# A metaformer block on eight cores: one PSUM bank per head for both score products, the first pair handled head by head

### Which function is being tuned?

```python
# x: (8, 16, 16, 96) float32
def conv_part(x, qkv_w, dwx_w, dwx_b, dw_w, dw_b, pw_w, pw_b):   # heads 8, windows 4x4, d = 12
    xc = mean of x over each of the 16 windows                   # 16 coarse tokens
    q, k, v = xc @ qkv_w.T by head
    attn = q @ k.T * d**-0.5
    indices = top 4 windows of attn for each window and head
    xo = softmax(attn) @ v
    Q, K, V = x @ qkv_w.T by head, by window
    # each token attends to the 64 tokens of the 4 chosen windows
    yo = softmax(Q @ K[indices].T * d**-0.5) @ V[indices]
    xn = dwconv3x3(repeat(xo, 4, 4), dwx_w, dwx_b)
    z = dwconv3x3(0.5 * xn + 0.5 * yo, dw_w, dw_b)
    return z @ pw_w.T + pw_b

def ffn_part(t, gate_w, gate_b, w1, b1, w2, b2):                 # 4 experts, top 2, hidden 384
    masked = top-2 of softmax(t @ gate_w + gate_b), made to sum to 1
    y[e] = gelu(t @ w1[e] + b1[e]) @ w2[e] + b2[e]
    return sum over e of masked[e] * y[e]

x = x + conv_part(layernorm(x), ...)
out = x + ffn_part(layernorm(x), ...)
```

### What was edited?

- Each head has one bank for both of its score products, in the order 0, 1, 4, 5, 2, 3, 6, 7. The banks of the later stages are renumbered to fit.
- Pair 0 is taken head by head: two maxima, two subtractions, two second products.
- In TensorE's queue the copy products of the coarse result (L794, L795) stand between the two halves of pair 2's subtraction, and the first weighing between the halves of pair 3's.
- VectorE's three memsets at L497 to L499 stand behind the maxima. The mean of the pointwise weights moves from ScalarE (L378) to VectorE, behind the maxima, as bn_stats and bn_aggr.
- GpSimd splits the first expert's weights ahead of the tap weights (L306) instead of behind them.
- In the head, VectorE copies the pooled sums before the second low-weight subtraction, and takes `t_lo` after `qbd`. One more warm-up product of 512 columns follows the wait for `rstd`.

```diff
--- before
+++ after
...
-        pw_part, pw_mid = sb("pw_part", [C + 1, C]), sb("pw_mid", [C + 1, COLS])
+        pw_stats, pw_mid = sb("pw_stats", [C + 1, 6]), sb("pw_mid", [C + 1, COLS + 1])
...
-        SCORE_A, SCORE_B, PV = (0, 1, 4, 5, 2, 3, 6, 7), (0, 1, 4, 5, 0, 1, 2, 3), (7, 4)
+        SCORES, REPLICA, PV = (0, 1, 4, 5, 2, 3, 6, 7), 0, (1, 4)
...
-        CONV, ZMAP = (0, 1), (COARSE, 3)
-        XT2, GATE, UP = (6, 7), 0, (2, 3, 4, 5)
-
-        Y = [(0, 0), (1, 1), (6, 6), (7, UP[0])]
+        CONV, ZMAP = (6, 7), (2, 3)
+        XT2, GATE, UP = (0, 1), 6, (2, 3, 4, 5)
+
+        Y = [(6, 6), (7, 7), (0, 0), (1, UP[0])]
...
+            def split_up(e):
+                some = slice(HCH * e, HCH * e + HCH)
+                nc.gpsimd.tensor_copy(w1_hi[:, some, :], w1_sb[:, some, :]).then_inc(w1_split, 1)
+                pool.wait_ge(w1_split, e + 1)
+                nc.gpsimd.tensor_tensor(w1_lo[:, some, :], w1_sb[:, some, :], w1_hi[:, some, :].bitcast(F32), ALU.subtract).then_inc(w1_parts, 1)
+
+            pool.wait_ge(w1_in, 16)
+            split_up(0)
             pool.wait_ge(small_in, 16)
             pool.wait_ge(pw_mean_done, 1)
             nc.gpsimd.tensor_scalar(pw_mid[:, 0:C], pw_sb, pw_mid[:, AT_MEAN:COLS], None, ALU.subtract).then_inc(pw_centred, 1)
             pool.wait_ge(pw_centred, 1)
             pool.wait_ge(pw_column, 1)
             for n, k in enumerate(PE_TAPS):
-                nc.gpsimd.tensor_scalar(tap_w[:, n, :], pw_mid[0:C, :], small_sb[0:C, S_DW + k:S_DW + k + 1], None,
+                nc.gpsimd.tensor_scalar(tap_w[:, n, :], pw_mid[0:C, 0:COLS], small_sb[0:C, S_DW + k:S_DW + k + 1], None,
                                         ALU.mult).then_inc(taps_ready, 1)
 
-            pool.wait_ge(w1_in, 16)
-            for e in range(EXPERTS):
-                some = slice(HCH * e, HCH * e + HCH)
-                nc.gpsimd.tensor_copy(w1_hi[:, some, :], w1_sb[:, some, :]).then_inc(w1_split, 1)
-                pool.wait_ge(w1_split, e + 1)
-                nc.gpsimd.tensor_tensor(w1_lo[:, some, :], w1_sb[:, some, :], w1_hi[:, some, :].bitcast(F32), ALU.subtract).then_inc(w1_parts, 1)
+            for e in range(1, EXPERTS):
+                split_up(e)
...
-            act.wait_ge(small_in, 16)
-            nc.scalar.activation(pw_part[:, :], pw_sb, ACT.Copy, scale=1.0 / C, accum_out=pw_mid[:, AT_MEAN:COLS]).then_inc(pw_mean_done, 1)
             for h in range(HEADS - 2):
                 exps(h)
...
             low_weights(1, 1)
-            low_weights(0, 2)
             dve.wait_ge(pool_psum, CHUNKS)
             nc.vector.tensor_copy(pooled[:, :], bank(POOLED)[0:C, 0:NWIN]).then_inc(pooled_done, 1)
-
-            dve.wait_ge(t_split, CHUNKS)
-            nc.vector.tensor_tensor(by_chunk(t_lo), turned, by_chunk(t_hi).bitcast(F32), ALU.subtract).then_inc(t_parts, 1)
+            low_weights(0, 2)
 
             dve.wait_ge(qc_psum, 1)
             dve.wait_ge(ind_in, 16)
             nc.vector.tensor_tensor(qbd[0:C, :, :], bank(COARSE)[0:C, 0:NWIN].unsqueeze(1).to_broadcast([C, HEADS, NWIN]),
                                     own_rows.unsqueeze(2).to_broadcast([C, HEADS, NWIN]), ALU.mult).then_inc(qbd_done, 1)
+            dve.wait_ge(t_split, CHUNKS)
+            nc.vector.tensor_tensor(by_chunk(t_lo), turned, by_chunk(t_hi).bitcast(F32), ALU.subtract).then_inc(t_parts, 1)
 
...
+
+            def maxima(h, heads):
+                dve.wait_ge(a_psum, h + heads)
+                some = ps[:, SCORES[h]:SCORES[h] + heads, :].rearrange("p b (c k) -> p (b c) k", c=CHUNKS)
+                nc.vector.tensor_reduce(row_max[:, h:h + heads, :].rearrange("p h c -> p (h c)"), some, AX.X, ALU.max).then_inc(a_max, heads)
+
+            maxima(0, 1)
+            maxima(1, 1)
+            for t in range(1, PAIRS):
+                maxima(2 * t, 2)
+            dve.wait_ge(small_in, 16)
+            nc.vector.bn_stats(pw_stats[:, :], pw_sb).then_inc(pw_stats_done, 1)
+            dve.wait_ge(pw_stats_done, 1)
+            nc.vector.bn_aggr(pw_mid[:, AT_MEAN:AT_MEAN + 2], pw_stats[:, :]).then_inc(pw_mean_done, 1)
+
+            dve.wait_ge(rep_psum, 1)
+            dve.wait_ge(upc_in, 16)
+            dve.wait_ge(upb_in, 16)
+            nc.vector.tensor_tensor(up_a[:, :], bank(REPLICA)[:, 0:C], upc_sb[:, U_W:U_W + C], ALU.mult).then_inc(up_a_done, 1)
+            rows = slice(0, TAPS_B * NWIN)
+            nc.vector.tensor_tensor(upb_sb[rows, B_W:B_W + C], bank(REPLICA)[rows, P:P + C], upb_sb[rows, B_W:B_W + C],
+                                    ALU.mult).then_inc(up_a_done, 1)
             nc.vector.memset(z_mid[:, :, :], 0.0).then_inc(z_zero, 1)
             nc.vector.memset(z_left[:, :, :], 0.0).then_inc(z_zero, 1)
             nc.vector.memset(g_prob[:, :, :], -1.0).then_inc(g_set, 1)
-
-            def maxima(h, heads):
...
-            for t in range(PAIRS):
-                maxima(2 * t, 2)
-
-            dve.wait_ge(rep_psum, 1)
-            dve.wait_ge(upc_in, 16)
-            dve.wait_ge(upb_in, 16)
-            nc.vector.tensor_tensor(up_a[:, :], bank(COARSE)[:, 0:C], upc_sb[:, U_W:U_W + C], ALU.mult).then_inc(up_a_done, 1)
-            rows = slice(0, TAPS_B * NWIN)
-            nc.vector.tensor_tensor(upb_sb[rows, B_W:B_W + C], bank(COARSE)[rows, P:P + C], upb_sb[rows, B_W:B_W + C],
...
             keep_warm(WARM_START, WARM_FIRST)
             pe.wait_ge(rstd_done, 1)
+            keep_warm(WARM_RSTD, WARM_FIRST)
             keep_warm(WARM_RSTD, WARM_FIRST, 2)
...
-            def lower(t, own):
+            def lower(heads, own):
                 for c in range(CHUNKS):
-                    for h in (2 * t, 2 * t + 1):
+                    for h in heads:
                         at = HALF * ((h + 1 - own) % 2)
-                        dst = bank(SCORE_B[h]).rearrange("p (c q) -> p c q", c=CHUNKS)
+                        dst = bank(SCORES[h]).rearrange("p (c q) -> p c q", c=CHUNKS)
                         ins = nc.tensor.matmul(dst[:, :, P * c + at:P * c + at + HALF], row_max[at:at + HALF, h, c:c + 1].to_broadcast([HALF, P]),
                                                neg_ident[at:at + HALF, at:at + HALF].unsqueeze(1).to_broadcast([HALF, CHUNKS, HALF]),
                                                start=(c == 0 and not own), stop=False, skip_group_check=True)
...
-            def scores_b(t):
-                pe.wait_ge(half_lowered, 2 * t + 2)
-                lower(t, 1)
+            def scores_b(heads):
+                pe.wait_ge(half_lowered, heads[-1] + 1)
+                lower(heads, 1)
                 for c in range(CHUNKS):
-                    for h in (2 * t, 2 * t + 1):
-                        rows, _ = head_rows(h)
-                        ins = nc.tensor.matmul(bank(SCORE_B[h])[:, TOK * c:TOK * c + TOK], kq_st[rows, t, 0, P * c:P * c + P],
+                    for h in heads:
+                        rows, t = head_rows(h)
+                        ins = nc.tensor.matmul(bank(SCORES[h])[:, TOK * c:TOK * c + TOK], kq_st[rows, t, 0, P * c:P * c + P],
...
@@ -769,32 +777,35 @@
             pe.wait_ge(ecT_done, 1)
             pe.wait_ge(vc_done, 1)
             nc.tensor.matmul(bank(COARSE)[:, 0:C], ecT[:, :], vc[:, :], start=True, stop=True).then_inc(xo_psum, 1)
+            pe.wait_ge(neg_ready, 1)
+            pe.wait_ge(a_max, 1)
+            lower((0,), 0)
+            scores_b((0,))
+            pe.wait_ge(a_max, 2)
+            lower((1,), 0)
             pe.wait_ge(kq_ready, PAIRS)
             scores_a(2)
-            pe.wait_ge(neg_ready, 1)
-            pe.wait_ge(a_max, 2)
-            lower(0, 0)
-            scores_b(0)
+            scores_b((1,))
             pe.wait_ge(a_max, 4)
-            lower(1, 0)
+            lower((2, 3), 0)
             pe.wait_ge(xo_scaled, 1)
             pe.wait_ge(v_ready, 1)
             scores_a(3)
-            scores_b(1)
+            scores_b((2, 3))
             pe.wait_ge(a_max, 6)
-            pe.wait_ge(exp_done, 2)
-            lower(2, 0)
-            scores_b(2)
-            pe.wait_ge(a_max, HEADS)
-            lower(3, 0)
-            scores_b(3)
+            lower((4, 5), 0)
             pe.wait_ge(xo_done, 1)
             pe.wait_ge(upc_in, 16)
+            pe.wait_ge(exp_done, 1)
             flat = xo_diag[:, :, :].rearrange("p h d -> p (h d)")
-            nc.tensor.matmul(bank(COARSE)[:, 0:C], upc_sb[:, U_REP:U_REP + P], flat, start=True, stop=True)
-            nc.tensor.matmul(bank(COARSE)[0:TAPS_B * NWIN, P:P + C], upc_sb[:, U_REP + P:U_REP + P + TAPS_B * NWIN], flat,
+            nc.tensor.matmul(bank(REPLICA)[:, 0:C], upc_sb[:, U_REP:U_REP + P], flat, start=True, stop=True)
+            nc.tensor.matmul(bank(REPLICA)[0:TAPS_B * NWIN, P:P + C], upc_sb[:, U_REP + P:U_REP + P + TAPS_B * NWIN], flat,
                              start=True, stop=True).then_inc(rep_psum, 1)
+            scores_b((4, 5))
+            pe.wait_ge(a_max, HEADS)
+            lower((6, 7), 0)
```

(24 more changed lines are left out.)

### What did one profiled run look like?

How to read it: one execution, slowest core, us unless ns; L and a number is a source line. 1 busy time by engine, 2 the same in 40 slices (tenths; PEclk the granted TensorE clock), 3 DMA queues, 4 the chain that set the end, 5 groups by cost and what they waited for, 6 DMA issues and landing times.

```text
span 40.5 us, 897 instructions; the slowest of 8 cores (39.8 to 40.5 us)
## 1 busy us (share of the span) xinstructions
PE 36.9 (91%) x306; PEld 30.0 (74%) x306; DVE 25.3 (62%) x98; ACT 20.7 (51%) x55; POOL 18.5 (46%) x37
## 2 busy tenths in 40 slices
PE   1999999999999997999999999999999999999600
PEld 1243478996777894779599899737999999999500
DVE  0868677288999999204444597095510789996500
ACT  0391370467877479698030599624693355333000
POOL 3997650596000799999999800550079000000000
PEclk9999999999999999999999999999999999999999
DMA  0190649997989950100000000000000000000021
GB/s 0 16 157 7 125 54 209 213 145 159 289 220 238 255 193 20 24 0 0 0 0 0 0 0 8 16 0 0 0 0 0 0 0 0 0 0 0 0 57 40
DMA packets 1828, 2.47 MB, mean 61 GB/s; under 512 B 720, under 2 KB 1584, under 8 KB 1824
## 3 DMA queue, kind: packets, MB, share of 16 engines
q1 hardware_dynamic: 1616, 2.34, 26.0%
q10 hardware_dynamic: 208, 0.09, 1.4%
HBM read 2.33 MB, written 0.10 MB: 60 GB/s over the span
## 4 chain that ended last, share of the span: by engine, by line
PE 89%; ACT 3%; issue 1%; DVE 1%
PE ps L637 17%; PE ps L877 13%; PE ps L726 6%; PE ps L834 5%; PE ps L748 4%; PE ps L865 4%; PE ps L666 4%; PE ps L866 3%; PE ps L868 3%; PE ps L673 3%; PE ps L715 3%; ACT probs L357 3%; PE ps L739 2%; PE ps L806 2%; PE ps L756 1%; PE ps L675 1%
## 5 line engine op out<-in xcount | busy, mean ns | idle before, releaser
L637 PE MATMUL ps<-const-bfloat16-1.0 128*128 128x512 bf16 (+2 forms) x21 | 7.7, 494 | 0.8 <-PEq L990 0.8
L877 PE MATMUL ps<-w_sb,hid 128*128 128x96 f32 x48 | 6.6, 269 | 0.0
L417 ACT ACTIVATE hid<-ps 128x256 f32<-128x256 f32 x12 | 4.5, 383 | 3.7 <-PE ps L868 3.7
L877 PEld LDWEIGHTS ps<-w_sb,hid 128*128 128x128 f32 x48 | 6.1, 191 | 0.0
L637 PEld LDWEIGHTS ps<-const-bfloat16-1.0 128*128 128x128 bf16 x21 | 2.7, 131 | 3.4 <-issue 2.8
L357 ACT ACTIVATE probs<-ps 128x512 f32<-128x512 f32 (+1 forms) x10 | 4.4, 512 | 1.1 <-PE ps L739 1.1
L504 DVE TENSOR_REDUCE row_max<-ps 128x4 fp32r<-128x1024 f32 x4 | 4.6, 1206 | 0.0
L865 PE MATMUL ps<-t_hi,w_hi 97*128 97x256 f32 x12 | 4.2, 353 | 0.0
L314 POOL TENSOR_TENSOR w_lo<-w_sb,w_hi 97x384 fp32r<-97x384 f32 x4 | 4.0, 1001 | 0.3
L726 PE MATMUL ps<-neg_ident,row_max 64*128 64x128 f32 x32 | 3.3, 283 | 0.4 <-ACT probs L357 0.2
L866 PE MATMUL ps<-t_hi,w_lo 97*128 97x256 f32 x12 | 3.3, 281 | 0.0
(11 more groups left out here) (163 smaller groups left out, 82.9 us busy)
## 6 DMA issues: line engine op xcount, KB each, us to landing
w_sb<-in_w SPq DMA_DIRECT2D x1, 672.0 KB, 8.3
w_sb<-in_w SPq DMA_DIRECT2D x1, 576.0 KB, 9.0
upc_sb<-in_upc SPq DMA_DIRECT2D x1, 248.0 KB, 4.3
b_sb<-in_b SPq DMA_DIRECT2D x1, 192.0 KB, 9.0
choose_b<-in_choose SPq DMA_DIRECT2D x1, 112.0 KB, 3.2
ind_b<-in_ind SPq DMA_DIRECT2D x1, 104.0 KB, 2.1
small_sb<-in_small SPq DMA_DIRECT2D x1, 103.7 KB, 3.4
out<-acc SPq DMA_DIRECT2D x2, 48.0 KB, 1.5
```

What stands on the lines that cost most here:

```text
L417: nc.scalar.activation(hid[:, n, :], bank(UP[n % len(UP)])[:, 0:TOK], ACT.Gelu).then_inc(hid_done, 1)
L637: nc.tensor.matmul(bank(k)[:, 0:blocks * P], ones(P), ones(blocks * P), start=True, stop=True)
L877: ins = nc.tensor.matmul(bank(Y[e][c])[:, C * c:C * c + C], hid[:, n, P * c:P * c + P], w2_sb[:, n, :], start=(j == 0 and (c == 0 or Y[e][ ...
```

### How long did it take before?

| what | value |
|---|---|
| time, median of 3 runs (lowest to highest) | 42.19 us (42.05 to 42.2) |
| time of the profiled execution | 42.2 us |
| its span, first to last instruction, slowest core (all cores) | 40.5 us (39.8 to 40.5) |
| busy: TensorE (PE), its weight loads (PEld) | 36.9 us (91%), 30.0 us (74%) |
| busy: VectorE (DVE), ScalarE (ACT), GpSimd (POOL) | 25.3, 20.7, 18.5 us |
| share of the chain that ended last: PE, ACT, issue, DVE | 89%, 3%, 1%, 1% |
| mean granted TensorE clock, by core | 0.994 to 1.000 |

### Did it help?

Run time went up by 9.7%.

The changed kernel takes 46.22 us (median of six, 46.19 to 46.4) against 42.17 us before (42.05 to 42.2): ratio 1.0965, 95% interval 1.0939 to 1.099. It is 4.05 us slower where 0.3 us was to be gained.

A forecast was written before the change was run, and what follows sets the result against it. Between about 13 and 20 us TensorE's own queue, with stalls from its neighbours, was taken to bound the kernel. Terms -0.6 + 0.1 + 0.1 + 0.2 were stated as about -0.3 us, giving 41.85 us, range 41.35 to 42.35.

The forecast's parts named there:

- Splitting the pair costs TensorE about 0.1 us: On TensorE, taking pair 0 head by head was to cost about 0.1 us.
- The last maximum stays near 16.4 us: On VectorE, memsets of some 0.6 us leave, but maxima wait for scores; the last stays near 16.4 us, no longer awaited.
- Both hidden hand-overs and the freed banks take about 0.6 us off TensorE's path: On TensorE, the 0.14 us bank wait goes and two hand-overs of about 0.25 us are hidden: about 0.6 us gained.
- GpSimd's splits end at some 24.6 us, still before they are needed: GpSimd's weight splits end about 1.5 us later, at some 24.6 us, before they are needed near 27.6 us.
- The extra warm-up costs 0.2 us: One more 512-column product delays the head: 0.4 us at the slow clock, 0.2 us, held likelier, if it has risen.
- The rival named for a slower kernel: Extra warm-up costs 0.43 us, later exponentials of pairs 2 and 3 hold last weighings 0.5 us: 42.5 us; slower 0.16.

### Why was the prediction wrong?

The prediction was 41.85 us with a range of 41.35 to 42.35 us; the kernel took 46.22 us. Two steps failed above all: the sum had no term for the clock, and it put the splitting of the first pair at 0.1 us. Its terms (0.6 us gained, 0.1, 0.1 and 0.2 us lost) also add up to 0.2 us gained and not to the 0.3 us that it stated, a slip that is small beside the miss.

These stretches, read from all eight cores of each profiled execution, separate the losses. The first column of times is when TensorE starts its first score product, the second how long it takes from there until it starts the first product behind the weighing, the third from there until it starts the last products of the convolution. What follows takes 14.9 to 15.1 us in every kernel.

| kernel | first scores at (us) | scores and weighing (us) | convolution (us) |
|---|---|---|---|
| before | 10.37 to 11.03 | 9.12 to 9.16 | 5.30 to 5.31 |
| changed, cores at full clock | 10.98 to 11.22 | 9.91 to 9.93 | 5.91 to 5.92 |
| changed, cores that lost clock | 10.32 to 10.43 | 13.36 to 13.74 | 5.31 to 5.65 |
| changed, wait filled by a product | 10.32 to 11.22 | 10.11 to 10.12 | 5.91 to 5.92 |
| changed, by head in an order without the wait | 10.44 to 11.20 | 9.15 to 9.17 | 5.91 to 5.92 |
| changed, first pair a pair | 10.38 to 11.26 | 9.19 to 9.20 | 5.91 to 5.92 |
| the same, the weights' mean and GpSimd's order as before | 10.27 to 11.23 | 9.19 to 9.21 | 5.30 to 5.31 |

**The clock, for which the sum had no term, is the main cause.** The change takes the first pair of heads one by one, and TensorE then waits for the hand-over between the two halves of a single head's subtraction with only two products around it. Behind that wait the granted clock of four of eight cores in the profiled execution fell from full speed to 0.50 of it (1.2 GHz), from about 14 us to about 24 us. The by-head order put alone into the kernel before took it from 42.16 to 46.08 us; taken out of the changed kernel, it left 43.08 us with no core below 0.991. One product of 512 columns on constants in the wait kept the clock of every core and gave 44.0 us; the same single heads in an order without the wait gave 43.05 us.

TensorE's busy time does not tell the kernels apart: 1.94 of the 2 us from 12 to 14 us in the kernel before and in the changed one alike. The number of products in that stretch does not either: 17 on a core that fell and 25 on the same core of the kernel before, but also 14 to 18 on the eight cores with the filler, none of which fell. What the runs show is that the fall comes with the unfilled wait; why the wait does it stays open. The Trainium skill ("TensorE: Matmul & The Clock Gate", What's actually happening) says "the default state is throttled, and activity releases the throttle", with 1.2 and 2.4 GHz as its two levels; the 0.50 and 1.00 of these rows agree. The same page (A second HAM failure mode) tells of short idle times between groups of products that make the clock swing, and the filler experiment agrees with that.

Which core falls changes between executions, and only part of it can be read. In the three profiled kernels that lose clock, the eight cores whose first score product started at 10.82 us or later all kept it; of the sixteen that started by 10.63 us, twelve fell. So the moment at which the wait comes seems to play a part, and does not decide alone. It also hides some of the loss: a core that fell needed 13.4 to 13.7 us in place of 9.9 us for the scores and the weighing, but it had started 0.6 to 0.9 us ahead of those that kept the clock, and waited less in the convolution, so that it ended only some 2.4 us later.

**Splitting the pair costs TensorE about 0.1 us, said the prediction.** On cores at full clock the stretch of scores and weighing took 9.92 us, against 9.16 us in the order without the wait and 9.20 us with the pair: the split cost 0.7 to 0.8 us there, and 0.45 us alone in the kernel before (9.60 against 9.15 us). The prediction gave no working for its 0.1 us; what it left out is the hand-over of a single head, whose products took 0.38 and 0.44 us for two each, and the third pair's first scores, pushed back behind head 0, for which VectorE waited 0.65 us. The filler in the wait added another 0.2 us to the stretch.

**The last maximum stays near 16.4 us, said the prediction.** On a full-clock core it ended at 16.95 us (14.60 + 2.35 us), for the same reason. As forecast, TensorE no longer waited for it.

**Both hidden hand-overs and the freed banks take about 0.6 us off TensorE's path, said the prediction.** They were hidden, and nothing came of it: with the first pair a pair and GpSimd's order restored, the stretch took 9.20 us against 9.15 us. The step had noted that ScalarE's last exponentials might return 0.1 us; they returned all of it, because the weighing and the copy products stand ahead of the products that release them. They ended 8.57 us behind the first scores, and 8.08 us in the kernel before.

**GpSimd's splits end at some 24.6 us, still before they are needed, said the prediction.** On core 1 they ended at 25.37 us in the changed kernel and at 24.56 us with the first pair a pair, in time for TensorE, but ran beside VectorE's convolution. One accumulation of 0.33 us took 1.04 us beside GpSimd's subtraction, and TensorE waited 0.38 us for the first of the sums. The splits end late mainly because GpSimd waits for the mean of the weights, which VectorE now takes behind the maxima: 2.24 us in the changed kernel, 1.33 us with the first pair a pair. This is read from the trace, and no run has it alone. With the mean and GpSimd's order both put back the kernel went from 43.08 to 42.46 us, and the convolution from 5.92 to 5.30 us. The Trainium skill ("SBUF — State Buffer", Who interferes with whom) says that the only contention among the engines is for one pair of ports that VectorE and GpSimd share, taken whole by one of them; the trace agrees in that only the two accumulations beside GpSimd's work were held up (0.46 and 1.04 us).

**The extra warm-up costs 0.2 us, said the prediction.** Right for the core that starts last: its first scores came at 11.20 to 11.26 us in the changed kernel and the four made from it that keep the product, and at 11.03 us in the kernel before, while the earliest cores started at 10.3 to 10.4 us in all of them. Without the product the slowest full-clock core of the changed kernel took 41.7 to 41.9 us in place of 42.1 us.

**The rival named for a slower kernel** (42.5 us, by the warm-up at the slow clock and late exponentials) had the two small terms, the warm-up and the wait for the exponentials, and neither the clock, nor the wait of the single head, nor GpSimd beside VectorE.

The slowest full-clock core of the changed kernel took 42.1 us and the slowest of the kernel before 40.5 us. Of these 1.6 us the later head is about 0.2, the wait of the single head 0.7, the interleaved queue 0.05 and the convolution 0.6 us. The clock makes another 2.4 us, to the 44.5 us of the slowest core.

### What carries over to other kernels?

When an edit splits work on TensorE into smaller pieces with a hand-over between them, look for the wait itself (the same count of products in twice the time) and not only at the busy time, and read the granted clock of every core: one unfilled wait of about 0.3 us here came with 0.7 us of lost order and 2.4 us of lost clock. Put independent products into such a wait, as the third pair's scores were in the kernel before and in the order that gave 43.05 us. When work is moved between halves to hide a hand-over, see what stands behind it in the queue and who waits for that; and when work moves later on GpSimd, look at what VectorE does at that time, and not only at when its result is needed.

### What was not expected of the hardware?

- The clock fell with TensorE busy for 1.94 of 2 us in the trace ahead of it, on three to five of eight cores of the three profiled executions that show it, and came back some 10 us later with the engine busy throughout (9.00 of 9.00 us at 0.50). On cores that fell for a shorter time the mean clock was 0.912 to 0.921 instead of 0.885.
- A product of 512 columns on constants (0.39 us in its record) inside the wait was enough: spans of 41.3 to 42.2 us on all cores in place of 44.3 to 44.5 us on four.
- One VectorE accumulation took 1.04 us beside a GpSimd subtraction of 1.00 us, one 0.46 us beside a GpSimd cast of 0.57 us, and the other four of the same six 0.33 us.
